# Sparse attention: head 2 weighted on ScalarE, three heads summed on GpSimd in a score kept for two tiles

**Profile.** The page is one execution under the profiler, slowest core; times in us unless marked ns, Lnnn a source line. Parts: engine busy times, 40 slices in busy tenths (PEclk is TensorE's granted clock), DMA queues, the critical chain, the costliest instruction groups (busy, mean ns, idle before and its releaser), DMA issues. The chain is left out here.

```text
span 2229.2 us, 27490 instructions
## 1 busy us (share of the span) xinstructions
PE 1560.2 (70%) x6887; PEld 1088.6 (49%) x6887; DVE 1592.7 (71%) x4067; ACT 1107.8 (50%) x1676; POOL 909.7 (41%) x771
## 2 busy tenths in 40 slices
PE   3879955858574996657266888848677888867582
PEld 3357742324432774355154655636455565654451
DVE  6327858475621785777976999999659999976778
ACT  2316633543231663325425787846256787753254
POOL 1646760140055586205424545423134544512054
PEclk9989987979687998768678999989799999988696
DMA  7322334000012232100010000000000000000001
GB/s 277 117 79 69 100 111 192 0 0 0 1 40 79 68 100 91 42 1 1 0 38 1 0 0 0 0 0 0 1 1 0 0 0 0 0 0 1 1 0 38
DMA packets 39515, 80.67 MB, mean 36 GB/s; under 512 B 13328, under 2 KB 21520, under 8 KB 38800
## 3 DMA queue, kind: packets, MB, share of 16 engines
q1 hardware_dynamic: 29072, 56.61, 7.1%
q0 software_dynamic: 9216, 19.02, 2.6%
q10 hardware_dynamic: 1152, 4.19, 0.5%
HBM read 39.64 MB, written 40.14 MB: 36 GB/s over the span
## 5 line engine op out<-in xcount | busy, mean ns | idle before, releaser
L2598 PE MATMUL ea_p_s<-e_ikt,ea_iqs 128*128 128x512 f32 x1024 | 282.5, 418 | 53.9 <-ACT ea_relu L2673 46.3
L2673 ACT ACTIVATE ea_relu<-ea_p_s 128x1024 f32<-128x1024 f32 x256 | 250.9, 1027 | 92.8 <-PE ea_p_s L2598 85.9
L2544 POOL TENSOR_TENSOR ea_relu<-ea_relu,e_tiebreak 128x1024 f32<-128x1024 f32 x64 | 150.6, 2378 | 252.2 <-ACT ea_relu L2679 252.2
L2598 PEld LDWEIGHTS ea_p_s<-e_ikt,ea_iqs 128*128 128x128 f32 x1024 | 183.2, 191 | 137.2 <-ACT ea_relu L2673 78.9
L2759 DVE MAX8 ea_cand<-ea_score 128x8 f32<-128x64 f32 x1024 | 181.0, 266 | 7.7 <-DVE ea_score L2752 7.7
L2604 PE MATMUL ea_p_l<-e_kt,ea_qs 128*128 128x512 f32 x256 | 123.2, 605 | 39.5 <-DVE g_x L2822 39.5
L2551 POOL TENSOR_TENSOR ea_relu<-ea_relu 128x1024 f32<-128x1024 f32 x64 | 150.5, 2377 | 0.0
L2679 ACT ACTIVATE ea_relu<-ea_relu,ea_first_weights 128x1024 f32<-128x1024 f32 x128 | 140.1, 1150 | 0.4 <-POOL ea_first_weights L2534 0.4
L2618 PE MATMUL ea_p_l<-ea_probt,e_v 128*128 128x128 f32 x1024 | 126.6, 284 | 7.5 <-ACT ea_probt L2690 7.5
L2612 PE MATMUL ea_p_l<-g_ident,ea_prob 128*128 128x128 f32 x512 | 72.7, 303 | 83.5 <-ACT ea_prob L2683 83.5
L2618 PEld LDWEIGHTS ea_p_l<-ea_probt,e_v 128*128 128x128 f32 x1024 | 121.0, 197 | 17.9 <-ACT ea_probt L2690 17.7
(11 more groups left out here) (727 smaller groups left out, 4301.7 us busy)
## 6 DMA issues: line engine op xcount, KB each, us to landing
x_slots<-early_zeros SPq DMA_DIRECT2D x16, 650.0 KB, 7.4
y_rows<-early_zeros SPq DMA_DIRECT2D x16, 512.0 KB, 11.3
ae_rows<-x_slots SPq DMA_DIRECT2D x8, 650.0 KB, 5.3
ce_rows<-x_slots SPq DMA_DIRECT2D x8, 650.0 KB, 5.5
ae_weights<-w_top SPq DMA_DIRECT2D x16, 256.0 KB, 2.7
ce_weights<-w_top SPq DMA_DIRECT2D x16, 256.0 KB, 2.7
g_x<-x SPq DMA_DIRECT2D x4, 512.0 KB, 6.0
af_w1t<-w1t_top SPq DMA_DIRECT2D x1, 2048.0 KB, 8.7
```

What stands on the lines that cost most here:

```text
L2544: nc.gpsimd.tensor_tensor(part, part, tiebreak[:, half * HALF:(half + 1) * HALF], ALU.add).then_inc(pooled.sem, 1)
L2598: last = nc.tensor.matmul(p_s[:, k % 2, c * GROUP:(c + 1) * GROUP], iqs[:, h, :], ikt[:, part, at:at + GROUP], start=(part == 0), stop=(pa ...
L2673: nc.scalar.activation(relu[:, k, :], p_s[:, k % 2, :], ACT.Relu).then_inc(rectified.sem, 1)
```

**Timings so far.**

| what | value |
|---|---|
| median of 3 runs | 2232.39 us (2231.82 to 2236.88) |
| the profiled execution's own time | 2230.96 us |
| its span in the profile | 2229.2 us |
| first and last mask of the attention (`prob` from `score`) | 1217.7 and 1993.0 us |
| busy over the span: PE, DVE, ACT, POOL | 1560.2, 1592.7, 1107.8, 909.7 us |
| busy from 1360 to 1400 us: PE, DVE, ACT, POOL | 32.22, 36.46, 31.31, 19.33 us of 40 |
| granted TensorE clock from 1360 to 1400 us | 1.00 |

**Task.**

```python
head_scores = jax.nn.relu(jnp.einsum('bqhd,bkd->bhqk', iq, ik))
index_scores = jnp.einsum('bhqk,bqh->bqk', head_scores, iw)
k = min(TOP_K, S)                                   # TOP_K = 32, S = 2048
_, top_idx = jax.lax.top_k(index_scores, k)
mask = jnp.zeros((B, S, S), dtype=bool)
mask = mask.at[jnp.arange(B)[:, None, None], jnp.arange(S)[None, :, None], top_idx].set(True)
attn_bias = jnp.where(mask, 0.0, -jnp.inf)
logits = jnp.einsum('bqd,bkd->bqk', Q, K) * scale + attn_bias
attn = jax.nn.softmax(logits, axis=-1)
attn_out = jnp.einsum('bqk,bkd->bqd', attn, V)
return attn_out @ w_o.T + b_o
```

**Modification.** ScalarE weights head 2 too, GpSimd adds the tie-break and heads 0 to 2 into `score`, which has a place for each of two tiles, and VectorE adds head 3 alone. On ScalarE the exponential opens the body of a tile and the rectifications of the last units move to its end; units 0 and 1 are scored and rectified two tiles ahead. TensorE's order changes with it, and `attend` waits for each half by itself. ScalarE's loop holds four tiles, GpSimd's and VectorE's two. The previous tile's rows are finished behind the last `max` instead of in round 1. The core of the diff:

```diff
-        score = s.sb("score", [P, SEQ])
+        score = s.sb("score", [P, 2, SEQ])
 # GpSimd
+            def sum_heads(n, par, h):
+
                 for half in range(HALVES):
...
+                    part = score[:, par, side(half)]
+                    pool.wait_ge(weighed.sem, weighed.ready(STEPS * n + HALVES * h + half))
+                    if h > 0:
+                        pool.wait_ge(summed.sem, summed.ready(STEPS * n + HALVES * (h - 1) + half))
+                    nc.gpsimd.tensor_tensor(part, relu[:, HALVES * h + half, :], part if h > 0 else tiebreak[:, side(half)], ALU.add)\
+                        .then_inc(summed.sem, 1)
+
+            def body(n, par, ahead=2):
                 take_queries(n)
...
+                if ahead > 1:
                     pool.wait_ge(scored.sem, scored.ready(UNITS * (n + 1) + 3))
                     first_pair(n + 2)
+                if ahead > 0:
+                    pool.wait_ge(masked.sem, masked.free(n + 1))
+                    pool.wait_ge(added.sem, added.ready(HALVES * n + 1))
+                    for h in range(EARLY):
+                        sum_heads(n + 1, 1 - par, h)
+                if ahead > 1:
+                    pool.wait_ge(scored.sem, scored.ready(UNITS * (n + 1) + UNITS - 1))
+                    last_pair(n + 2)
+                    pool.wait_ge(weighed.sem, weighed.ready(STEPS * (n + 1) + STEPS - 1))
+                    take_weights(n + 2)
 # TensorE
             def attend(n):
-                pe.wait_ge(prob_t_kept.sem, prob_t_kept.ready(2 * n + 1))
...
+                for half in range(2):
+                    pe.wait_ge(prob_t_kept.sem, prob_t_kept.ready(2 * n + half))
...
+            def body(n, behind=True, ahead=2):
+                if ahead > 0:
+                    score_units(n + 1, (2, 3))
                 if behind:
                     transpose_probs(n - 1)
-                if ahead:
-                    score_units(n + 1, range(2, FIRST))
+                    attend(n - 1)
+                if ahead > 0:
+                    pe.wait_ge(last_queries.sem, last_queries.ready(n + 1))
+                    score_units(n + 1, (4, 5))
                 if behind:
-                    attend(n - 1)
+                    project(n - 1)
                 pe.wait_ge(queries.sem, queries.ready(n))
                 take_logits(n, (2, 3)).then_inc(late_logits.sem, 1)
+                if ahead > 0:
+                    score_units(n + 1, (6, 7))
                 take_logits(n, (1,))
-                if behind:
-                    project(n - 1)
 
                 pe.wait_ge(finished.sem, finished.free(n))
                 take_logits(n, (0,)).then_inc(logits.sem, 1)
-                if ahead:
-                    pe.wait_ge(last_queries.sem, last_queries.ready(n + 1))
-                    score_units(n + 1, range(FIRST, UNITS))
+                if ahead > 1:
+                    pe.wait_ge(first_queries.sem, first_queries.ready(n + 2))
+                    score_units(n + 2, (0, 1))
 # ScalarE
-            def body(n, behind=True, ahead=True):
-                rectify(n, range(FIRST, UNITS))
+            def body(n, behind=True, ahead=2):
                 if behind:
                     exponentials(n - 1)
-                if ahead:
-                    rectify(n + 1, range(2))
+                if ahead > 0:
+                    weigh(n + 1, 0, (0,))
                 if behind:
                     keep_transposed(n - 1)
-                if ahead:
-                    weigh(n + 1, 0)
-                    rectify(n + 1, range(2, FIRST))
+                if ahead > 0:
+                    weigh(n + 1, 0, (1,))
+                    rectify(n + 1, (2, 3))
+                    weigh(n + 1, 1)
                 if behind:
                     keep_output(n - 1)
-                if ahead:
-                    weigh(n + 1, 1)
...
+                if ahead > 0:
+                    rectify(n + 1, (4, 5))
+                    weigh(n + 1, 2)
+                    rectify(n + 1, (6, 7))
+                if ahead > 1:
+                    rectify(n + 2, (0, 1))
...
-            with act.Fori(1, N - 1) as n:
-                body(n)
-            body(N - 1, ahead=False)
+            body(1)
+            with act.Fori(0, (N - 4) // 4) as i:
+                for k in range(4):
+                    body(4 * i + k + 2)
 # VectorE
+            def add_last_head(n, par):
+                for half in range(HALVES):
+                    part = score[:, par, side(half)]
+                    dve.wait_ge(rectified.sem, rectified.ready(UNITS * n + UNITS - HALVES + half))
+                    dve.wait_ge(summed.sem, summed.ready(STEPS * n + STEPS - HALVES + half))
+                    nc.vector.scalar_tensor_tensor(part, relu[:, STEPS + half, :], weight(n, IH - 1), part, ALU.mult, ALU.add)\
+                        .then_inc(added.sem, 1)
...
-                    if behind and r == 1:
-                        finish_rows(n - 1)
                 link(nc.vector.max(after[:, :], every))
+                if behind:
+                    finish_rows(n - 1)
...
-            select(0, behind=False)
-            with dve.Fori(1, N) as n:
-                select(n)
+            select(0, 0, behind=False)
+            with dve.Fori(0, (N - 2) // 2) as i:
+                select(2 * i + 1, 1)
+                select(2 * i + 2, 0)
+            select(N - 1, 1)
```

More of the change, by code:

```diff
@@ L2468, in attention_select @@
     HALVES = 2
-    FIRST = 4
+    EARLY = 3
+    STEPS = HALVES * EARLY
     SPAN = 64
@@ L2481, in attention_select @@
         best = s.sb("best", [P, 8])
-        after = s.sb("after", [P, 8])
         prob = s.sb("prob", [P, SEQ])
         probt = s.sb("probt", [P, SEQ])
-        first_weights = s.sb("first_weights", [P, 2])
+        early_weights = s.sb("early_weights", [P, EARLY])
+        after = s.sb("after", [P, 8])
         half_least, least, total, inv, eighth, unsure = (
@@ L2501, in attention_select @@
         weighed = s.counter("weighed")
-        pooled = s.counter("pooled", FIRST)
-        added = s.counter("added", FIRST)
+        summed = s.counter("summed", STEPS)
+        added = s.counter("added", HALVES)
         vdone = s.sem("vdone")
@@ L2507, in attention_select @@
         flags_in = s.sem("flags_in")
-        masked = s.counter("masked")
+        masked = s.counter("masked", 2)
         exped = s.counter("exped")
@@ L2521, in weight, with side @@
             return iw[:, bass.ds(n, 1), h]
+        def side(half):
+            return slice(half * HALF, (half + 1) * HALF)
         @block.gpsimd
         def _(pool):
-            pool.sem_inc(pooled.sem, FIRST)
+            pool.sem_inc(summed.sem, STEPS)
             def first_pair(n):
@@ L2533, in take_weights @@
             def take_weights(n):
-                nc.gpsimd.tensor_copy(first_weights[:, :], iw[:, bass.ds(n, 1), 0:2].rearrange("p a h -> p (a h)"))\
+                nc.gpsimd.tensor_copy(early_weights[:, :], iw[:, bass.ds(n, 1), 0:EARLY].rearrange("p a h -> p (a h)"))\
                     .then_inc(weights_in.sem, 1)
             def take_queries(n):
+                pool.wait_ge(logits.sem, logits.free(n))
                 nc.gpsimd.tensor_copy(qs[:, :], qt[:, bass.ds(P * n, P)]).then_inc(queries.sem, 1)
-            def break_ties(n):
+            def sum_heads(n, par, h):
@@ L2558, in ahead_of @@
+            def body(n, par, ahead=2):
                 take_queries(n)
[L2559 to L2562, removed]
+                if ahead > 1:
                     pool.wait_ge(scored.sem, scored.ready(UNITS * (n + 1) + 3))
                     first_pair(n + 2)
-                add_second_head(n + 1)
+                if ahead > 0:
[8 more added lines that the diff above has]
+                    take_weights(n + 2)
@@ L2569, in _ @@
             take_weights(0)
-            break_ties(0)
             pool.wait_ge(scored.sem, scored.ready(3))
             first_pair(1)
[L2573 to L2578, removed]
+            for h in range(EARLY):
+                sum_heads(0, 0, h)
+            pool.wait_ge(scored.sem, scored.ready(UNITS - 1))
+            last_pair(1)
+            pool.wait_ge(weighed.sem, weighed.ready(STEPS - 1))
+            take_weights(1)
+            body(0, 0)
+            with pool.Fori(0, (N - 4) // 2) as i:
+                body(2 * i + 1, 1)
+                body(2 * i + 2, 0)
+            body(N - 3, 1)
+            body(N - 2, 0, ahead=1)
+            body(N - 1, 1, ahead=0)
         @block.sync
@@ L2615, in attend @@
             def attend(n):
-                pe.wait_ge(prob_t_kept.sem, prob_t_kept.ready(2 * n + 1))
-                for k in range(N):
-                    last = nc.tensor.matmul(p_l[:, 0:P], v[:, k, :], probt[:, k * P:(k + 1) * P],
-                                            start=(k == 0), stop=(k == N - 1))
+                for half in range(2):
+                    pe.wait_ge(prob_t_kept.sem, prob_t_kept.ready(2 * n + half))
```

(103 more changed lines are left out.)

**Predicted.** VectorE was taken to set the pace before the change; afterwards three engines come within 2 us of each other and their order decides, a 19.8 us chain per tile. 2232 - 48 (steady tiles) + 6 (batch starts) = 2190 us, between 2172 and 2211.

**Outcome.** Run time went up by 0.83%.

The changed kernel takes 2252.15 us (median of 4 runs, 2247.0 to 2255.25) against 2232.11 us for the kernel before (median of 4 runs, 2230.47 to 2236.88): 1.0083 times as long, 95% interval 1.0064 to 1.0102. It is slower by about 20 us where 42 us less had been forecast.

A forecast was written before the change was run, and what follows sets the result against it.

The forecast's parts named there:

- VectorE is what bounds the stage.: In the sparse attention before the change, VectorE sets the pace: busy 36.5 us of 40, TensorE 32.2, ScalarE 31.3, GpSimd 19.3.
- Its period falls from about 21.4 to 18.8 us.: VectorE's time per attention tile, once head 2's two weighted additions of 1.31 us each leave it.
- The steady tiles, which were to save 48 us: About 30 steady attention tiles, each forecast to save 1.6 us (19.8 against 21.4), 48 us in all.
- GpSimd's 14.1 us of additions lie "under both".: GpSimd's six additions of 2.35 us a tile, plus some copies, were to fit under VectorE's 18.8 and ScalarE's 19.2 us.
- ScalarE's sum: ScalarE's own work per tile: 8 rectifications, 6 weighings, an exponential, two copies and small items, about 19.2 us.
- the chain of 19.8 us a tile: From one exponential's end through transposing, weighings, projection, logits, last masked half and branch to the next exponential, by 19.8 us.
- the table loads, of which three in four were to go: ScalarE's table loads of 1.28 us; about three in four were to go because its loop now covers four tiles.
- About 3 us at the start of each batch.: Cost of the third head's weighing and additions before VectorE can begin: about 3 us a batch, 6 in all.
- The strongest way to the other side: Lockstep leaves 2.5 us of wait per tile: period 22.3 us, time about 2267 us; slower by over 0.3% got 0.08.

**Why the prediction was wrong.**

The changed kernel took 2252 us after 2232, where 2190 had been forecast. The main cause of the slowdown is that VectorE's mask (which makes `prob` from `score`) and the small comparison of one element a row before it now run while GpSimd adds, and that these wait for one another. The mask took 3.34 us instead of 1.28 and the comparison 1.41 instead of 0.41, in the mean of all tiles: 3.06 us more a tile, where the change had taken 2.56 us of weighted additions off VectorE. Net, that is 0.5 us more; measured were 0.6 (a period, mask to mask, of 22.00 us after 21.40). With the comparison alone rewritten so that it no longer waits, the kernel took 2192 us.

- **VectorE is what bounds the stage.** Right, before and after: starting from the 21.40 us of before, what changed in VectorE's own records over ten steady tiles gives the period of the changed kernel (21.95 us for 22.00) and of four of the five variants within 0.2 us. The exception is the kernel that held GpSimd's last two additions back until the mask was made: 20.29 us for 20.61, and there VectorE was also idle for 0.2 us a tile more.
- **"Its period falls from about 21.4 to 18.8 us."** This is the step that failed. The 2.56 us did go, but the prediction carried all other VectorE instructions over at their old durations, the mask's 1.28 us among them, and the mask and the comparison grew by 3.06 us. The steady tiles, which were to save 48 us, cost 18 us more. With only the comparison rewritten to read one tensor the period was 20.09 us and the kernel took 2192 us; with the mask also in a form that does not wait (its factor left out, 2.34 us instead of 1.28) the period was 19.82 us and the time 2186 us. That both come close to the forecast of 2190 us is no proof of the chain that it was added up from: VectorE's own durations give these periods.
- **GpSimd's 14.1 us of additions lie "under both".** As work they do: GpSimd was busy 176 us of 240. What was not asked is when they run. Before, the 9.4 us of additions ended at about the moment at which the mask began, and the comparison, 0.37 us in one tile and 0.77 in the next, ended with them: the trace of before held the sign of the wait. With 14 us there is an addition running at the mask in every tile but the last of a batch. Two additions that nobody reads, put into the kernel before, made it 79 us slower by the same two instructions (the mask took 3.34 us there as well).
- **ScalarE's sum and the chain of 19.8 us a tile** from one exponential to the next. Not refuted and not shown. In the changed kernel ScalarE waited for VectorE before each steady exponential, 1.1 to 3.7 us, so it did not set the pace there. With the comparison rewritten (period 20.09 us) it had no idle time before them any more, so the two engines were by then about even; the shortest period, 19.82 us, is explained by VectorE's own sum as well. Of the table loads, of which three in four were to go, 13 of 14 went.
- **About 3 us at the start of each batch.** Somewhat small. From the first scoring matmul (1186.77 us before, 1185.32 us in the changed kernel) to the first mask it was 4.4 us more in batch one, and 4.1 us more from the last mask of batch one to the first of batch two.
- **The strongest way to the other side** was given as a wait of 2.5 us a tile left by the lockstep, a period of 22.3 us and a time of about 2267 us (its own 30 tiles at 0.9 us and 6 us for the starts add up to 2265). A wait did turn the sign, and the period of 22.00 us comes near, but by another mechanism: holding GpSimd's last two additions back until the mask was made, one more wait in the lockstep, made the kernel 45 us faster (2207 us).

How the waits work, as far as the runs show it: the comparison reads two tensors and waits for the end of the addition that is running. Just as it is through, GpSimd's next addition begins, and the mask waits for that one from start to end, then needs 1.1 us. That is why the mask's time is so constant (3.43 to 3.50 us in 30 of 32 tiles) while the comparison's varies from 0.21 to 2.41 us. With the comparison rewritten the mask waits only once, for a remainder, and both together fall from 4.74 to 2.20 us. The Trainium skill, page "SBUF — State Buffer", section "Who interferes with whom", says that a VectorE instruction with two SBUF inputs contends with a GpSimd instruction that reads SBUF, that `tensor_scalar` can contend unless it is the form that also writes out its accumulator, and that the one that comes second blocks fully. The runs agree on all three: a pair of two-tensor weighted additions went from 2.48 to 3.92 us beside GpSimd's additions, the accumulator form took 2.33 us in all 32 tiles, and GpSimd's additions were not slowed down by a share: in the changed kernel 171 of 192 took about 2.4 us and 21 about 3.4, and in the tile that starts at 1353.16 us the extra 1.0 us was the time for which the mask still had to run.

**What to carry to other kernels.**

Before work moves from VectorE to GpSimd, ask of each VectorE instruction that will then overlap it whether it has a fast one-source form or reads two tensors: its duration in a trace in which GpSimd was quiet is not its duration afterwards. A record that grew without idle time in front of it, next to an untouched line, is such a wait; lay the other engine's start and end times beside it. A tiny instruction can be the expensive one: a comparison of one element a row that reads two tensors waited up to 2.41 us for an addition to end, and made the mask behind it miss its turn as well; rewritten with one tensor and two scalar operands it saved 60 us.

**What the runs showed of the hardware that was not expected.**

- An instruction of one element a row took 1.41 us in the mean and 2.41 at most, against 0.21 where it did not have to wait; the same arithmetic with one tensor and two scalar operands took 0.27 us with GpSimd at work.
- Two VectorE instructions in a row that both wait for GpSimd can lose two turns: in one tile of the changed kernel an addition ended at 1353.23 us, the comparison at 1353.25, and GpSimd's next addition had started at 1353.19, before the mask (recorded from 1353.16) got through. With the comparison rewritten the mask mostly waited only for the rest of one addition.
- The mask in its fast form takes 1.28 us and in the accumulator form 2.33 us. Beside back-to-back additions of 2.36 us the fast form mostly took 1.66 to 1.85 us when it waited for a remainder, and about 3.47 us when it waited for a whole one.
